# A transformer block on one core: the attention stage's fills of PSUM are dealt anew over the 16 steps of a batch

## The chip, the cores and the metric

The kernel runs on one core of one Trainium2 chip. The metric is device time in microseconds, the median over timed runs. The engines are named as in the profile: PE (TensorE; PEld is its weight load), DVE (VectorE), ACT (ScalarE), POOL (GpSimd) and SP (which issues transfers).

## The reference, cut to what matters

`x` is 16 batches of 256 rows of 128 floats. Four parts follow one another, each on a layer norm of the running `x` and added to it: an element-wise mixing part, a mixture of experts, softmax attention with 16 heads of width 8, and the same mixture of experts again. The change touches the third part alone:

```
qkv = x @ qkv_w.T + qkv_b                      # x: [16, 256, 128], normalised
q, k, v = 16 heads of width 8 each
attn = softmax(q @ k.T * 8 ** -0.5)            # per batch and head: 256 x 256
out = (attn @ v) joined over the heads
x = x + out @ out_w.T + out_b
```

## The kernel before, in words

The attention stage is one loop over the batches, with a *body* for each batch b. A body has 16 *steps* s, and a step is one head out of 16 pairs of head group and row half, two 256-column halves each. In step s of body b the engines do this:

- PE computes a score tile of the next batch b+1 (`score`, rows `ps<-kst,qst`, queries by keys) and the transposed score tile of the batch b itself (`scoreT`, rows `ps<-hlo,kst`), 2 matmuls each, 32 of 128 array rows in each. Both go into pairs of PSUM banks used in turn, so PE may be at most two steps ahead of whoever reads them.
- DVE takes the row maximum of the score tile (`maximum`, L2242). The maxima of b+1 are needed in the next body, where they are subtracted ahead of the exponential.
- ACT takes the exponential of the transposed tile (`exp`, L1606).

Around that, PE has two more kinds of work. `weigh` multiplies probabilities and values (L1258, 8 matmuls on 32 array columns each), once for every half group of four steps, so eight times in a body. And 13 *fills* prepare or finish a batch: each fills one PSUM bank and one other engine then empties it. They are, with the place in the program that writes and the engine that reads: `turn` (transpose of a normalised batch, read by ACT), `QK` (query and key projection of b+2; ACT, then DVE `qk_lo`), `K0`, `Q0`, `K1`, `Q1` (keys and queries stacked by heads, ACT), `values` (value projection of b+1, ACT), `maxima0` and `maxima1` (maxima turned, DVE adds them to the queries into `qst2`), `back0` and `back1` (weighted sums of b-1 turned back, DVE `normalise`), `attn` (the normalised sums turned, ACT `attn_hi`, then DVE `attn_lo`), and `out` (output projection, DVE `add_result`).

All fills share the PSUM banks 6 and 7 by turns. The list `names` of a body, sorted by the table `AT` (fill to step), fixes the turn, and `Body.free` gives the reader of the fill two places earlier: `attn_fill` lets PE wait for that reader before it writes. So a fill's wait depends on which fill stands two places ahead of it in the list and on where its reader stands in the step order of ACT or DVE. Every engine runs its instructions strictly in the order written in its own `attn_body` (PE L1288, ACT L1613, DVE L2276); nothing overtakes a waiting instruction.

Some bodies carry more. Bodies 1, 5 and 9 take the layer norm of a further group of four batches (statistics on DVE in steps 0 and 1, a square root on ACT in step 3 with two table loads, a copy on ACT in step 10). Bodies 5, 9 and 13 also begin the norm for the following mixture of experts. `POSTS` puts extra fills of that second norm and its router into bodies 7, 8, 11, 12, 13, 14 and 15, mostly at steps 6 and 11. Bodies 0, 14 and 15 lack some of the usual fills.

Of the kernel before, what the change touches and what calls it, by code (L numbers as in the profile page):

```python
# [34 lines left out]
def build(nc, x, W_q, W_k, W_v, qkv_w, qkv_b, out_w, out_b, gate_w, gate_b, sh_w1, sh_b1, sh_w2,  # L35
# [50 lines left out]
    with ctx:  # L86
# [302 lines left out]
        class Att:  # L389
# [30 lines left out]
        VARS = {5: 0, 9: 1, 13: 2}  # L420
        STACKS = {"K0": (1, 0), "Q0": (0, 0), "K1": (1, 1), "Q1": (0, 1)}

# [39 lines left out]
        def attention(start, body, end):  # L462
            def names(b, output, ahead, project, turn):
                skip = ((() if output else ("back0", "back1", "attn", "out")) + (() if ahead else ("values", "maxima0"))
                        + (() if project else ("QK", *STACKS)) + (() if turn else ("turn",)))
                base = [(AT[x], 0, x) for x in ORDER if x not in skip]
                return [x for _, _, x in sorted(base + [(s, 1, x) for s, x in POSTS.get(b, {}).items()],
                                                key=lambda f: f[:2])]

            def last_two(b, names):  # L470
                return [reader(x, b) for x in names[-2:]]

            stacks = [x for x in ORDER if x == "QK" or x in STACKS]
            second = ["values"] + stacks[:-1] + ["maxima0", "Q1"]
# [403 lines left out]
        def _(pe):  # L878
# [310 lines left out]
            def stack(body, name, b):  # L1189
                o = attn_fill(body, name)  # L1190
                if name == "K0":
                    pe.wait_ge(Att.qk, b + 1)
# [22 lines left out]
            def score(b, u, s, n):  # L1215
                jp, c, hh = s // 8, s // 4 % 2, s % 4
                if s % 8 == 0 and n == 0:
                    pe.wait_ge(Att.stack, 4 * b + place(f"Q{jp}") + 1)
                if n == 0 and not (isinstance(b, int) and 16 * b + s < 2):
# [74 lines left out]
            def attn_body(b, u, body, output, ahead, project2):  # L1294
                for s in range(16):
                    for n in range(2):
                        if ahead:
                            score(b + 1, 1 - u, s, n)
                        scoreT(b, u, s, n)
                    if output and s in (1, 2):  # L1300
                        weigh(b - 1, 1 - u, 3, s - 1)
                    if s == 1 and output:
                        turn_back(body, b - 1, 0)
                    if s == 2 and project2 and body.split is not None:
                        turn_ahead(body, b + 2)
                    if s == 3:
# [3 lines left out]
                    if s >= 5 and s % 2 == 1:  # L1310
                        weigh(b, u, (s - 5) // 4, (s - 5) // 2 % 2)
                    if s == 5 and ahead:
                        values(body, b + 1)
                    if s == 7 and output:
                        turn_back(body, b - 1, 1)
                    if s == 8 and project2:
                        stack(body, "K0", b + 2)
                    if s == 9 and ahead:
                        maxima(body, b + 1, 0)
                    if s == 10 and output:  # L1320
                        turn_attn(body, b - 1)
                    if s == 12 and project2:
                        stack(body, "Q0", b + 2)
                    if s == 13 and output:
                        out_project(body, b - 1)
                    if s == 14 and project2:
                        stack(body, "K1", b + 2)
                    if s == 15 and project2:
                        stack(body, "Q1", b + 2)
                    if body.post(s, "P"):  # L1330
# [13 lines left out]
            def attn_start(body, body1):  # L1344
# [5 lines left out]
                for s in range(16):  # L1350
                    score(0, 0, s, 0)
                    score(0, 0, s, 1)
                    if s in (4, 6, 8):
                        stack(body1, ("K0", "Q0", "K1")[s // 2 - 2], 1)
                    if s == 12:
                        maxima(body1, 0, 0)
                    if s == 14:
                        stack(body1, "Q1", 1)

# [23 lines left out]
        def _(act):  # L1383
# [233 lines left out]
            def attn_body(b, u, body, output, ahead, project2):  # L1617
                for s in range(16):
                    exp(b, s)
                    if s == 2 and project2 and body.split is not None:  # L1620
                        copy_ahead(body, b + 2)
                    if s == 2 and output:
                        sums_out(b - 1, 1)
# [6 lines left out]
                    if (b, s) == (13, 13):  # L1630
                        post_exp(0)
                    if s == 4 and project2:
                        qk_hi(body)
                    if s == 5 and ahead:
                        values(body, 1 - u)
                    if s == 8 and project2:
                        stack(body, "K0", u)
                    if s == 10 and output:
# [3 lines left out]
                    if s == 12:  # L1642
                        sums_out(b, 0)
                    if s == 12 and project2:
                        stack(body, "Q0", u)
                    if s == 15 and project2:
                        stack(body, "K1", u)
                        stack(body, "Q1", u)
                    if body.post(s, "P"):
# [52 lines left out]
        def _(dve):  # L1702
# [574 lines left out]
            def attn_body(b, u, body, output, ahead, project2):  # L2277
                for s in range(16):
# [20 lines left out]
                    if s == 5 and project2:  # L2299
                        qk_lo(body, b + 2)  # L2300
                    if s == 7 and ahead:
                        negate(b + 1, 0)
                    if s == 8 and output:
                        normalise(body, b - 1, 1)
                    if s == 10 and ahead:
                        maxima(body, 1 - u, 0)
                    if s == 11 and output:
                        attn_lo(body, b - 1)
                    if s == 14 and output:
                        add_result(body, b - 1)  # L2310
                    if s == 15 and output:
                        moments(b - 1)
# [90 lines left out]
```

## Time and profile before

| | us |
|---|---|
| median of 3 timed runs | 857.75 (857.54 to 858.3) |
| profiled execution | 854.39 |
| its span | 852.6 |
| attention bodies 0 to 15 within the span | 342.5 to 631.5 |

| engine | busy us of the span | share |
|---|---|---|
| PE | 689.0 | 81% |
| PEld | 490.0 | 57% |
| DVE | 631.4 | 74% |
| ACT | 536.6 | 63% |
| POOL | 483.6 | 57% |

The profiled execution is one run: its own time lies 1.8 us above its span and 3.4 us below the median. A busy share is an average over stages with different limits, so the attention stage has to be read by itself, body by body. Matmuls are pipelined in the profile: one of 0.28 us may start 0.12 us after the last, so the distance from start to start says what a group of them costs, and not the length of its row.

### The profile page before, as it was taken

How to read it: one execution, taken by the hardware profiler on the slowest of the kernel's cores; microseconds unless marked ns; L12 is line 12 of the kernel's file. 1: busy time of each engine (PE TensorE's matmuls, PEld its weight loads, DVE VectorE, ACT ScalarE, POOL GpSimd, SP SyncE). 2: the span in 40 equal slices, each digit the busy share in tenths (PEclk: the TensorE clock that was granted, in tenths of full speed). 3: DMA queues.
4: the chain of work that ended last, by engine and by line, in shares of the span. 5: the costliest groups of instructions: out<-in, count | busy, mean ns of one | idle time of the engine just before them, and what ended most of it. 6: DMA issues, size and time to landing. Idle time of an engine off the chain costs nothing.

```text
span 852.6 us, 22796 instructions
## 1 busy us (share of the span) xinstructions
PE 689.0 (81%) x7807; PEld 490.0 (57%) x7808; DVE 631.4 (74%) x1403; ACT 536.6 (63%) x1268; POOL 483.6 (57%) x497
## 2 busy tenths in 40 slices
PE   1575499699999717889989989988989949999980
PEld 0343489588988603334434434443448938988980
DVE  6689888477777335889989888887866138888848
ACT  4656854366666323788888888876865436666640
POOL 3997616678773478668047006103677727777740
PEclk9889599899999956799989989998999969999995
DMA  7222300133335111101000000000011312223236
GB/s 195 75 74 31 99 2 2 49 88 86 84 88 68 51 49 38 33 7 36 12 1 2 2 2 2 2 2 1 28 56 55 110 52 84 87 80 90 72 108 199
DMA packets 62745, 46.88 MB, mean 55 GB/s; under 512 B 8771, under 2 KB 57067, under 8 KB 62680
## 3 DMA queue, kind: packets, MB, share of 16 engines
q1 hardware_dynamic: 53592, 28.02, 12.0%
q0 software_dynamic: 9088, 17.98, 8.0%
q8 instruction: 42, 0.69, 0.3%
q14 instruction: 23, 0.19, 0.1%
HBM read 26.76 MB, written 20.13 MB: 55 GB/s over the span
## 4 chain that ended last, share of the span: by engine, by line
PE 57%; DVE 20%; ACT 8%; issue 5%; POOL 5%; DMA 2%; SPq 1%; DVEq 0%; ACTq 0%; POOLq 0%
PE ps L880 30%; PE ps L1024 12%; DVE mx L2242 6%; PE ps L1258 5%; PE ps L1039 3%; POOL rows L830 3%; DVE xres L2139 2%; PE ps L1116 2%; POOL gy L759 2%; PE ps L1271 2%; ACT xn L1395 1%; ACT scratch L1606 1%; DVE hlo L2235 1%; ACT hl L1404 1%; DVE hhi L2229 1%
## 5 line engine op out<-in xcount | busy, mean ns | idle before, releaser
L1482 ACT ACTIVATE h<-ps,b1T 128x256 f32<-128x256 f32 x440 | 172.0, 479 | 56.8 <-PE ps L880 56.8
L2242 DVE TENSOR_REDUCE mx<-ps 128x2 f32<-128x512 f32 x256 | 171.8, 687 | 30.4 <-PE ps L880 29.0
L1606 ACT ACTIVATE scratch<-ps 128x512 f32<-128x512 f32 x256 | 149.4, 604 | 37.4 <-PE ps L880 36.1
L880 PE MATMUL ps<-xg,w1s 128*128 128x256 f16 x936 | 118.0, 277 | 11.5 <-issue 10.0
L1024 PE MATMUL ps<-w2s,hhi 128*128 x1248 | 117.3, 219 | 0.0
L841 POOL DMA_INDIRECT ytok<-yst,didx x78 | 89.6, 1148 | 43.1 <-DVE yst L2073 22.4
L745 POOL DMA_INDIRECT scratch<-rows,tok_i x78 | 91.6, 1174 | 26.8 <-issue 20.4
L1508 ACT ACTIVATE xg<-ps 128x512 f16<-128x512 f16 x78 | 46.6, 597 | 95.3 <-PE ps L1116 95.2
L880 PE MATMUL ps<-kst,qst 32*128 32x256 f16 x512 | 97.6, 290 | 11.0 <-DVE mx L2242 10.9
L880 PEld LDWEIGHTS ps<-xg,w1s 128*128 x936 | 88.4, 99 | 26.0 <-issue 15.6
L2015 DVE SCALAR_TENSOR_TENSOR hlo<-h,hhi 128x1024 f16<-128x1024 f32 x78 | 95.6, 1225 | 2.7
L880 PE MATMUL ps<-hlo,kst 32*128 32x256 f16 x512 | 94.8, 283 | 3.2 <-ACT scratch L1606 2.8
L1024 PEld LDWEIGHTS ps<-w2s,hhi 128*128 128x128 f16 x1248 | 86.2, 98 | 0.3
L1024 PE MATMUL ps<-w2s,hlo 128*128 x624 | 85.9, 219 | 0.0
L1258 PE MATMUL ps<-scratch,vx 128*32 128x256 f32 x1024 | 84.1, 402 | 0.3 <-ACT scratch L1606 0.3
L759 POOL DMA_INDIRECT gy<-ysorted,slot_i x64 | 61.8, 965 | 37.5 <-DMA ysorted<-yst 18.7
L830 POOL DMA_INDIRECT rows<-hl,slot_i x64 | 62.6, 978 | 19.4 <-issue 18.9
L2013 DVE TENSOR_SCALAR hhi<-h 128x1024 f16<-128x1024 f32 x78 | 54.5, 699 | 23.9 <-ACT h L1482 20.6
L776 POOL TENSOR_SCALAR yst<-xres,mean,rstd 128x128 f32<-128x128 f32 x24 | 18.7, 788 | 80.2 <-DVE rstd L2205 80.2
L1039 PE MATMUL ps<-w2f,h 128*128 128x128 f32 x512 | 63.0, 277 | 0.4 <-ACT h L1482 0.4
L2073 DVE SCALAR_TENSOR_TENSOR yst<-ps,b2s 128x256 f32<-128x256 f32 x78 | 33.1, 425 | 38.7 <-PE ps L1024 38.6
L1039 PEld LDWEIGHTS ps<-w2f,h 128*128 128x128 f32 x512 | 59.7, 192 | 1.0 <-ACT h L1482 0.7
(313 smaller groups left out, 1348.6 us busy)
## 6 DMA issues: line engine op xcount, KB each, us to landing
gy<-rows SPq DMA_DIRECT2D x39, 136.0 KB, 2.2
ysorted<-yst SPq DMA_DIRECT2D x39, 128.0 KB, 1.8
h<-in_L_ffn_ew SPq DMA_DIRECT2D x16, 256.0 KB, 3.0
scratch<-ytok SPq DMA_DIRECT2D x16, 256.0 KB, 3.4
xres<-in_L_attn_a_x SPq DMA_DIRECT2D x4, 512.0 KB, 6.0
rows<-hl SPq DMA_DIRECT2D x4, 512.0 KB, 3.1
out_x<-xres SPq DMA_DIRECT2D x4, 512.0 KB, 4.3
scratch<-rows,tok_i POOLq DMA_INDIRECT x78, 2.8
```

What stands on the lines that cost most here:

```text
L745: pool.indirect_dma_start(grow[:, BT * (f % 4) + t, :], None, rows_dram, bass.IndirectOffsetOnAxis(ap=tok_i[:, n:n + 1], axis=0))\
L759: pool.indirect_dma_start(gy[:, f % 4, TOPK * c + k, :], None, y_dram, bass.IndirectOffsetOnAxis(ap=slot_i[:, k, t:t + 1], axis=0))\
L830: pool.indirect_dma_start(region_dram, bass.IndirectOffsetOnAxis(ap=slot_i[:, k, t:t + 1], axis=0), hl[:, t, :], None).then_inc(Post.sent, 16)
L841: pool.indirect_dma_start(ytok_dram, bass.IndirectOffsetOnAxis(ap=didx[:, u, t:t + 1], axis=0), yst[:, u, t, :], None, bounds_check=most, ...
L880: return pe.matmul(o, a, b, start=start, stop=stop)
L1024: last = pe.matmul(YB[u % 2][:, t, :], h[:, u % 2, at:at + P], w, start=(c, k, t) == (0, 0, 0), stop=(c, k, t) == (CH - 1, 2, BT - 1), ski ...
L1039: pe.matmul(YB[q % 2][:, t, :], h32[:, q % 2, at:at + P], w2f[:, c * D:(c + 1) * D], start=(c, t) == (0, 0), stop=False, skip_group_check= ...
L1258: last = pe.matmul(ps[32 * hh:32 * hh + 32, 4 + jp, n * SEQ:(n + 1) * SEQ], vx[:, u, kc, 4 * (2 * jp + n) + hh, :], prb[:, (4 * g + hh) % ...
L1482: last = act.activation(h32[:, u % 2, f], HB[u % 2][:, f], ACT.Gelu_apprx_tanh, bias=b1T[:, ds(e * CH + c, 1)], scale=1.0 / PS)
L1606: act.activation(prb[:, (s // 4 * 4 + (s + 2) % 4) % 8, :], ps[:, s % 2, :], ACT.Exp, scale=HD ** -0.5 / (PS * PS))\
L2015: dve.scalar_tensor_tensor(hlo[:, u, :], h32[:, u, :], XS, hhi[:, u, :], ALU.mult, ALU.subtract)\
L2242: dve.tensor_reduce(mx[:, c, j:j + 5:4], ps[:, 2 + s % 2, :].rearrange("p (n k) -> p n k", n=2), AX_X, ALU.max).then_inc(Att.mx, 1)
```

## The change

The table `AT` gets new steps and a new order, and the three `attn_body` functions are written in that order:

- On PE the eight `weigh` calls stand at odd steps (1, 3, 5, ..., 15), and no fill stands there but `attn` at step 9 (and the extra fills at 9 and 11). The other 12 fills stand at even steps: `back0` at 0, `turn` and `maxima1` at 2, `QK` at 4, `back1` at 6, `Q0` at 8, `maxima0` and `values` at 10, `Q1` and `out` at 12, `K0` and `K1` at 14.
- Queries are stacked ahead of keys: Q0, Q1, K0, K1 in place of K0, Q0, K1, Q1. `score` waits for K0 or K1 where it waited for Q0 or Q1.
- ACT empties one fill a step: its copies for `Q0`, `Q1`, `K0`, `K1` stand at steps 8, 12, 14, 15, `qk_hi` at 5, `attn_hi` at 9, `values` at 11, the two copies of weighted sums (`sums_out`) at 4 and 13.
- DVE has `normalise` at 1 and 7, `qk_lo` at 6, `negate` at 8, `attn_lo` at 10, `maxima` at 3 and 11, `add_result` at 13, `moments` at 14.

```diff
-        AT = {"back0": 1, "turn": 2, "maxima1": 3, "QK": 4, "values": 5, "back1": 7, "K0": 8, "maxima0": 9, "attn": 10,
-              "Q0": 12, "out": 13, "K1": 14, "Q1": 15}
+        AT = {"back0": 0, "turn": 2, "maxima1": 2, "QK": 4, "back1": 6, "Q0": 8, "attn": 9, "maxima0": 10, "values": 10,
+              "Q1": 12, "out": 12, "K0": 14, "K1": 14}
...
# PE, attn_body
-                    if output and s in (1, 2):
-                        weigh(b - 1, 1 - u, 3, s - 1)
-                    if s == 1 and output:
+                    if s in (1, 3) and output:
+                        weigh(b - 1, 1 - u, 3, (s - 1) // 2)
+                    if s >= 5 and s % 2 == 1:
+                        weigh(b, u, (s - 5) // 4, (s - 5) // 2 % 2)
+                    if s == 0 and output:
                         turn_back(body, b - 1, 0)
...
-                    if s == 9 and ahead:
+                    if s == 9 and output:
+                        turn_attn(body, b - 1)
+                    if s == 10 and ahead:
                         maxima(body, b + 1, 0)
-                    if s == 10 and output:
-                        turn_attn(body, b - 1)
+                        values(body, b + 1)
...
# ACT, attn_body
-                    if s == 2 and output:
+                    if s == 4 and output:
                         sums_out(b - 1, 1)
...
-                    if s == 5 and ahead:
-                        values(body, 1 - u)
...
+                    if s == 11 and ahead:
+                        values(body, 1 - u)
...
# DVE, attn_body
-                    if s == 2 and output:
+                    if s == 1 and output:
                         normalise(body, b - 1, 0)
...
-                    if s == 10 and ahead:
+                    if s == 10 and output:
+                        attn_lo(body, b - 1)
+                    if s == 11 and ahead:
                         maxima(body, 1 - u, 0)
-                    if s == 11 and output:
-                        attn_lo(body, b - 1)
```

How the rows move is seen in the order of the instructions, with the semaphore on which each waits. First PE in a full body before, from `maxima0` of step 9 (`ident16,hlo`) over the four score matmuls of step 10 to `attn` (`ident32,h32`) and the scores of step 11:

```order
L880 MATMUL ps<-ident16,hlo 128x128 [waits t_neg,t_attn]
L880 MATMUL ps<-ident16,hlo 128x128 x3
L880 MATMUL ps<-kst,qst 128x256 [waits t_mx]
L880 MATMUL ps<-hlo,kst 128x256 [waits t_prob]
L880 MATMUL ps<-kst,qst 128x256
L880 MATMUL ps<-hlo,kst 128x256
L1279 MATMUL ps<-ident32,h32 128x128 [waits t_attn,t_stack]
L1279 MATMUL ps<-ident32,h32 128x128
```

The same place now: `attn` of step 9, the scores of step 10, `maxima0`, and `values` (`wbT,xT` and `bt,cXS`) directly behind it.

```order
L1279 MATMUL ps<-ident32,h32 128x128
L880 MATMUL ps<-kst,qst 128x256 [waits t_mx]
L880 MATMUL ps<-hlo,kst 128x256 [waits t_prob]
L880 MATMUL ps<-kst,qst 128x256
L880 MATMUL ps<-hlo,kst 128x256
L880 MATMUL ps<-ident16,hlo 128x128 [waits t_neg,t_stack]
L880 MATMUL ps<-ident16,hlo 128x128 x3
L880 MATMUL ps<-wbT,xT 128x128 [waits t_alo]
L880 MATMUL ps<-wbT,xT 128x128 x2
L880 MATMUL ps<-bt,cXS 128x128
```

`values` came from step 5 to step 10, and what it waits for is now `t_alo`, which DVE's `attn_lo` sets. DVE before, from the maximum of steps 9 and 10 over `maxima0`'s addition (`hlo<-ps,qst`) and the maximum of step 11 to `attn_lo` (`xg<-ps,xg`), and on to `add_result`:

```order
L2242 TENSOR_REDUCE mx<-ps 128x2 [waits t_score] x2
L2235 TENSOR_TENSOR hlo<-ps,qst 128x512 [waits t_full]
L2242 TENSOR_REDUCE mx<-ps 128x2 [waits t_score]
L2266 SCALAR_TENSOR_TENSOR xg<-ps,xg 128x256 [waits t_ahi,t_full]
L2242 TENSOR_REDUCE mx<-ps 128x2 [waits t_score] x3
L2270 SCALAR_TENSOR_TENSOR xres<-ps,xres 128x256 [waits t_full]
```

The same stretch of DVE now, where the first row is the maximum of steps 9 and 10:

```order
L2241 TENSOR_REDUCE mx<-ps 128x2 [waits t_score] x2
L2265 SCALAR_TENSOR_TENSOR xg<-ps,xg 128x256 [waits t_ahi,t_full]
L2241 TENSOR_REDUCE mx<-ps 128x2 [waits t_score]
L2234 TENSOR_TENSOR hlo<-ps,qst 128x512 [waits t_full]
L2241 TENSOR_REDUCE mx<-ps 128x2 [waits t_score] x2
L2269 SCALAR_TENSOR_TENSOR xres<-ps,xres 128x256 [waits t_full]
```

`attn_lo` and the addition for `maxima0` have changed places, and both stand behind a maximum that reads the score tile of the step before them in PE's order. Last, PE around step 6 in a body with an extra fill (`ident16,hl`, L965), now:

```order
L880 MATMUL ps<-hlo,kst 128x256
L1271 MATMUL ps<-ident32,h32 128x128 [waits t_oT,t_q2]
L1271 MATMUL ps<-ident32,h32 128x128 x3
L965 MATMUL ps<-ident16,hl 128x128 [waits p_lo,t_qk]
L965 MATMUL ps<-ident16,hl 128x128 x3
```

The extra fill waits for `t_qk`, set by `qk_lo`, as it did before, but `qk_lo` has moved on DVE from step 5 to step 6, and `back1` (L1271) has come from step 7 to just ahead of the extra fill.

## Rows read from the trace of the kernel before

**Rows 1.** Windows, attention stage: span, busy us (instructions) of PE, PEld, DVE, ACT, POOL, clock.

```profile
342.50:631.50 289.00, 267.71 (x3055) 121.55 (x3055) 249.29 (x583) 236.74 (x475) 121.19 (x141) 0.95 0.04 12
```

**Rows 2.** Windows of single bodies: 1, 3, 5 and 8.

```profile
359.90:379.50 19.60, 16.53 (x196) 7.41 (x188) 17.22 (x47) 17.36 (x34) 10.83 (x12) 1.00 0.00 1
...
395.77:411.69 15.92, 15.87 (x196) 7.31 (x188) 14.79 (x33) 13.68 (x29) 9.45 (x11) 1.00 0.12 34
...
427.61:449.17 21.56, 18.51 (x196) 8.10 (x188) 18.01 (x55) 17.88 (x34) 11.12 (x13) 0.84 0.00 1
...
484.50:502.20 17.70, 17.25 (x220) 8.29 (x212) 15.19 (x33) 14.91 (x34) 0.00 (x0) 1.00 0.00 1
```

**Rows 3.** Timeline of PE in body 3: start, us, line, tiles, count.

```profile
395.07 0.28 PE L880 MATMUL ps<-kst,qst 32*128 32x256 f16 x1
...
395.40 0.64 PE L1258 MATMUL ps<-scratch,vx 128*32 128x256 f32 x8
395.97 0.66 PE L1271 MATMUL ps<-ident,h 128*128 128x128 f32 x4
396.56 0.28 PE L880 MATMUL ps<-kst,qst 32*128 32x256 f16 x1
...
396.88 0.64 PE L1258 MATMUL ps<-scratch,vx 128*32 128x256 f32 x8
...
397.78 0.28 PE L880 MATMUL ps<-kst,qst 32*128 32x256 f16 x1
...
398.22 0.40 PE L880 MATMUL ps<-ident,hlo 128*128 128x128 f16 x4
398.55 0.28 PE L880 MATMUL ps<-kst,qst 32*128 32x256 f16 x1
...
401.08 0.28 PE L880 MATMUL ps<-kst,qst 32*128 32x256 f16 x1
...
401.53 0.64 PE L1258 MATMUL ps<-scratch,vx 128*32 128x256 f32 x8
...
409.01 0.61 PE L880 MATMUL ps<-hhi,place 128*128 128x256 f16 x4
409.55 0.28 PE L880 MATMUL ps<-kst,qst 32*128 32x256 f16 x1
```

**Rows 4.** Timeline of DVE in body 3.

```profile
396.98 0.69 DVE L2242 TENSOR_REDUCE mx<-ps 128x2 f32<-128x512 f32 x1 [0.20 <-PE ps L880]
397.59 0.25 DVE L2258 RECIPROCAL rsum<-ps 128x16 f32<-128x16 f32 x1
397.87 0.29 DVE L2260 TENSOR_TENSOR h<-ps,rsum 128x128 f32<-128x128 f32 x1
...
400.78 0.88 DVE L2229 SCALAR_TENSOR_TENSOR hhi<-ps,qkb,hhi 128x256 f16<-128x256 f32 x2
...
405.83 0.68 DVE L2235 TENSOR_TENSOR hlo<-ps,qst 128x512 f16<-128x512 f32 x1
406.42 0.68 DVE L2242 TENSOR_REDUCE mx<-ps 128x2 f32<-128x512 f32 x1
407.02 0.41 DVE L2266 SCALAR_TENSOR_TENSOR xg<-ps,xg 128x256 f16<-128x256 f32 x1
```

**Rows 5.** Timeline of PE, extra fill at step 6 of body 8.

```profile
490.48 0.40 PE L965 MATMUL ps<-ident,hl 128*128 128x128 f16 x4 [0.24 <-DVE hhi L2229]
```

**Rows 6.** Timeline of PE in body 1, a wait of `maxima1`.

```profile
364.32 0.40 PE L880 MATMUL ps<-ident,hlo 128*128 128x128 f16 x4 [1.42 <-DVE h L2260]
```

**Rows 7.** Timeline of ACT in body 1: a table load, and the copy at step 10.

```profile
363.61 1.28 ACT L1553 ACT_TABLE_LOAD   x1
...
373.45 1.06 ACT L1558 ACTIVATE hl<-yst 128x1024 f16<-128x1024 f32 x1
```

**Rows 8.** Windows of 1 us in bodies 1 and 5: PE's busy time and clock.

```profile
363.00:364.00 1.00, 0.00 (x0) 0.00 (x0) 0.95 (x4) 0.98 (x3) 0.00 (x0) 1.00 0.00 0
431.00:432.00 1.00, 0.00 (x0) 0.00 (x0) 0.97 (x6) 0.98 (x2) 0.00 (x0) 0.78 0.00 0
```

More of the change, by code:

```diff
@@ L473, in attention @@
             stacks = [x for x in ORDER if x == "QK" or x in STACKS]
-            second = ["values"] + stacks[:-1] + ["maxima0", "Q1"]
+            second = ["values"] + stacks[:-1] + ["maxima0", "K1"]
             start(Body(-2, 0, stacks, [None, None]),
@@ L1190, in stack @@
                 o = attn_fill(body, name)
-                if name == "K0":
+                if name == "Q0":
                     pe.wait_ge(Att.qk, b + 1)
@@ L1217, in score @@
                 if s % 8 == 0 and n == 0:
-                    pe.wait_ge(Att.stack, 4 * b + place(f"Q{jp}") + 1)
+                    pe.wait_ge(Att.stack, 4 * b + place(f"K{jp}") + 1)
                 if n == 0 and not (isinstance(b, int) and 16 * b + s < 2):
@@ L1353, in attn_start @@
                     if s in (4, 6, 8):
-                        stack(body1, ("K0", "Q0", "K1")[s // 2 - 2], 1)
+                        stack(body1, ("Q0", "Q1", "K0")[s // 2 - 2], 1)
                     if s == 12:
@@ L1357, in attn_start @@
                     if s == 14:
-                        stack(body1, "Q1", 1)
+                        stack(body1, "K1", 1)
             def attn_end(body, b):
@@ L1631, in attn_body @@
                         post_exp(0)
-                    if s == 4 and project2:
+                    if s == 5 and project2:
                         qk_hi(body)
-                    if s == 5 and ahead:
-                        values(body, 1 - u)
                     if s == 8 and project2:
-                        stack(body, "K0", u)
-                    if s == 10 and output:
+                        stack(body, "Q0", u)
+                    if s == 9 and output:
                         attn_hi(body)
@@ L1641, in attn_body @@
                         next_hi(body.group)
-                    if s == 12:
+                    if s == 11 and ahead:
+                        values(body, 1 - u)
+                    if s == 12 and project2:
+                        stack(body, "Q1", u)
+                    if s == 13:
                         sums_out(b, 0)
-                    if s == 12 and project2:
-                        stack(body, "Q0", u)
+                    if s == 14 and project2:
+                        stack(body, "K0", u)
                     if s == 15 and project2:
                         stack(body, "K1", u)
-                        stack(body, "Q1", u)
                     if body.post(s, "P"):
@@ L2298, in attn_body @@
                         maxima(body, u, 1)
-                    if s == 5 and project2:
+                    if s == 6 and project2:
                         qk_lo(body, b + 2)
-                    if s == 7 and ahead:
+                    if s == 7 and output:
+                        normalise(body, b - 1, 1)
+                    if s == 8 and ahead:
                         negate(b + 1, 0)
-                    if s == 8 and output:
-                        normalise(body, b - 1, 1)
-                    if s == 10 and ahead:
+                    if s == 10 and output:
+                        attn_lo(body, b - 1)
+                    if s == 11 and ahead:
                         maxima(body, 1 - u, 0)
-                    if s == 11 and output:
-                        attn_lo(body, b - 1)
+                    if s == 13 and output:
+                        add_result(body, b - 1)
                     if s == 14 and output:
-                        add_result(body, b - 1)
-                    if s == 15 and output:
                         moments(b - 1)
```

18 lines of the change are left out of this document (7 added, 11 removed).

## The prediction

> **What bounds the kernel now.** I read the table of engines and slices first, then windows over the attention stage, then windows of single bodies, then the timelines of PE and DVE in one body. The change touches the attention stage alone, which takes 289.0 us of the span, and there PE is busy 267.7 us, DVE 249.3, ACT 236.7 [rows 1]. The reader should see that no engine is far from full, and that PE is nearest. In a body without extra work, body 3, that is plainer: 15.92 us long, PE busy 15.87 of it, DVE 14.79, ACT 13.68 [rows 2]. I take body 3 for all bodies without extra work.
>
> Then the timeline of PE [rows 3], read from start to start. A step's four score matmuls take 0.32 us (396.56 to 396.88), a `weigh` 0.57 (395.40 to 395.97), `back0` 0.59 (395.97 to 396.56), a transpose such as `maxima1` 0.33 (398.22 to 398.55), a stack 0.54 (409.01 to 409.55). `values` and `out` stream as many columns as a stack, so 0.55. Two steps with no fill between them cost 0.33 for both (395.07 to 395.40), since they lie in different row groups of the array; the other such pair, steps 6 and 7, costs 0.45. PE hardly waits: `maxima1` comes at 398.22, where step 3 began at 397.78 and needed 0.32, so it waited 0.12, for `normalise`, which ended at 397.87 + 0.29 = 398.16 [rows 3, 4]. So PE sets the pace of a plain body, and each wait that PE gets in the new order adds to it.
>
> Two delays are read from the same rows. DVE starts a maximum 0.42 us after PE starts the step's scores (396.56 to 396.98), and PE starts 0.06 us after the DVE instruction it waits for (398.16 to 398.22). A maximum holds DVE 0.61 us (396.98 to 397.59), the addition for `maxima0` has a row of 0.68, `attn_lo` 0.41, `qk_lo` 0.88 for both halves [rows 4].
>
> **The change part by part.** No instruction is added or removed; all DMAs stay. The cost is where PE waits.
>
> *Grouping on PE.* The pairs of steps 0, 1 and 6, 7 are parted, since each step now has a `weigh` or a fill behind it. That loses 0.31 and 0.19 us of overlap. Against it, four pairs of full-array fills now touch (`turn` with `maxima1`, `maxima0` with `values`, `Q1` with `out`, `K0` with `K1`). A stack streams 4 x 256 columns, which at 2.4 GHz is 0.43, and takes 0.54, so about 0.11 belongs to the change of shape around it, and each touching pair saves at most that: 0.44. Net +0.06 a body, over 14 bodies +0.8. The Trainium skill ("TensorEngine Tiling (Array Packing)", Tiling Modes, Key Properties) says that a change of tiling mode drains the array while tiles of one mode run beside each other. The rows agree: 0.33 for two neighbouring steps. By counting drains alone, the new order, with two fewer runs of one mode in a body, would gain 0.2 us a body; the row of the pair shows that the lost overlap is worth more than those drains.
>
> *`values` at step 10.* It waits for `attn_lo`, which stands on DVE behind the maximum of step 10, whose scores PE issued just before. From the start of the scores: 0.42 + 0.61 + 0.41 + 0.06 = 1.50 us. PE is there after the scores and `maxima0`, 0.32 + 0.33 = 0.65. So PE waits at least 0.85. Walking the body from step 0, DVE enters step 10 some 0.3 us late (`qk_lo`, `normalise` and `negate` now stand at steps 6, 7, 8, close together), so up to 1.15. I take 0.95. Queued behind are the scores of step 11 and thus the next maximum and the next exponential: DVE stands idle as well. Even were DVE the bound of the body, it would lose the time from the end of `attn_lo` to its next maximum: 0.06 + 0.55 + 0.42 = 1.03. It holds in bodies 1 to 14: 13.3 us.
>
> *`Q1` at step 12.* It waits for the reader of `maxima0`, the addition at DVE's step 11: 0.42 + 0.61 + 0.68 + 0.06 = 1.77 after the start of step 11. PE arrives after 0.32 + 0.57 + 0.32 = 1.21. Wait 0.56, in the ten bodies 0 to 6, 9, 10, 12: 5.6 us.
>
> *Extra fills at step 11* (bodies 7, 8, 11, 13, 14). There the extra fill takes that wait, and meets it earlier, at 0.32 + 0.57 = 0.89: wait 0.88, five times, 4.4 us.
>
> *Extra fills at step 6* (7, 8, 11, 12). They wait for `qk_lo`, now in the same step: 0.42 + 0.61 + 0.88 + 0.06 = 1.97 against scores and `back1`, 0.32 + 0.59 = 0.91. Wait 1.06, where before it was 0.24 [rows 5]: 4 x 0.82 = 3.3 us.
>
> *Places that stay covered.* `maxima1` at step 2: PE arrives 0.57 + 0.32 + 0.33 after the scores of step 1, `normalise` is done at about 1.35, wait 0.13 as before. `K1`: `add_result` is released at 0.42 + 0.61 + 0.41 + 0.06 = 1.50 from step 13, PE arrives at 1.75. `Q0` behind `qk_lo`: 1.97 against 2.12 from step 6. These cost 0; should DVE be 0.3 late they cost up to 0.2 each, within the range. Scores now wait for K0's copy on ACT at step 14, which ends some 0.5 us ahead of need. Plain bodies thus grow by about 0.06 + 0.95 + 0.56 = 1.6.
>
> *Bodies 1, 5, 9.* `maxima1` waits for `normalise` behind the statistics (1.42 us in body 1 [rows 6]) and stood behind step 3's scores; now it stands ahead of them. `normalise` comes one maximum sooner, near 363.7, but step 3's exponential and the table loads behind it (first at 363.61 [rows 7]) start only after `maxima1` (0.33), the scores (0.45) and the exponential (0.6), near 365.1, 1.4 later. Bounds 0 and 1.5 a body; I take 1.2 for body 1 and 0.6 each for 5 and 9, where PE is late on its own at the lower clock: +2.4. ACT's 1.06 us copy at step 10 [rows 7] now falls beside PE's wait for `attn_lo`; that takes back 0.6 each: -1.9. In body 13 and parts of 5 and 9 PE runs at 1.2 GHz and comes later to its waits, which I put at -1.4.
>
> Sum: 0.8 + 13.3 + 5.6 + 4.4 + 3.3 + 2.4 - 1.9 - 1.4 = 26.5 us. Against the profiled execution's own 854.39 that gives 880.9; it ran 3.4 us under the median, and timed runs are compared at the median, so 857.75 + 26.5 = 884.3.
>
> **The rivals.**
>
> *A, PE's work was the bound and evening it out helps; the new waits are paid by slack.* For it: no instruction is added, and fills at even steps leave the queue steadier. If DVE's 14.79 busy us became the bound, a plain body would fall from 15.92 to between that and DVE's time, about 15.3: 14 bodies x 0.6 = -8, or 849. Against: the wait of `values` is within one step, so nothing ahead of it can be late enough to pay it.
>
> *B, the waits are real but half paid,* by PE arriving late at them (DVE, ACT or PE itself behind by half a microsecond in most bodies). Sum 10 to 16: about 871.
>
> *C, the clock falls too.* Body 5 is 1.96 us longer than body 1 with almost the same work, at a mean clock of 0.84 against 1.00 [rows 2]. PE stood idle for a whole microsecond in both, and in one of them the clock then fell from 2.4 to 1.2 GHz [rows 8]. If the waits at steps 10 and 12 bring that about in 5 to 12 more bodies, that is 10 to 23 us on top: about 900. Against it: half a microsecond to one of waiting among full work is less idle than body 1 has at the full clock. The Trainium skill ("TensorE: Matmul & The Clock Gate", A second HAM failure mode) tells of short idles between groups of matmuls that make the clock swing; in this trace body 3, with its short waits, and body 1, with a long one, kept 1.00, so here the rule is not yet borne out.
>
> *D, the second half pays and the first gains:* the earlier `normalise` spares bodies 5 and 9 the low clock, -2 each, everything else as forecast: 880, within the main case.
>
> **How the numbers follow.** Forecast with D: 0.66, own range 875 to 892. B: 0.15. C: 0.11. A: 0.04. No change within 0.2%, that is 1.7 us, about what a measurement of this kernel can tell: 0.02. Other slower cases: 0.02. The range of 867 to 893 holds the main case and most of B, and leaves out A and most of C. The chance of slower is 0.66 + 0.15 + 0.11 + 0.02 = 0.94, same 0.02, faster 0.04.
>
> **What would show it right or wrong.** Right: plain bodies near 17.5 us; on PE, a wait of 0.8 to 1.1 us ahead of the first `wbT,xT` matmul after `maxima0`, released by DVE's `xg` row (L2265), 14 times; one of about 0.55 ahead of a stack, released by DVE's `hlo` row (L2234); about 1 us ahead of L965 released by `hhi` (L2228) in four bodies; DVE and ACT idle for as long right after; DVE's and ACT's busy times unchanged. Wrong: plain bodies at or below 16 us, DVE's idle waits for PE no longer than before, or a clock below 1.00 in bodies 2, 3, 4 or 6, which would be C. Should PE's waits be there and the body not longer, then PE was not the bound.

## The result, and the profile after

| | median us | runs | mean clock, median | us at 1.2 GHz |
|---|---|---|---|---|
| before | 857.98 (851.14 to 858.85) | 10 | 0.907 to 0.909 | 156 to 160 |
| changed | 911.64 (902.15 to 918.85) | 10 | 0.857 | 261 |

The ratio is 1.0593, 95% interval 1.0544 to 1.0641: slower, as forecast, but by 54 us between the medians where 26.5 were forecast, and outside the stated range of 867 to 893. The clock of before is that of its runs beside the experiments, in four groups. The last column is worked out from what each run records: a mean granted clock of 0.857 over 911.6 us, with 1.0 for 2.4 GHz and 0.5 for 1.2 GHz, is 2 x (1 - 0.857) x 911.6 = 261 us at the lower of the two. The ratio leaves out the two timed runs of the changed kernel that lie more than 1.5% above its fastest (the other eight have a median of 908.35 us, with 253 us at 1.2 GHz), and the profiled run (919.91 us, clock 0.847) is as long as those two, so its bodies are read one by one and not as a sum.

First the page of the changed kernel: engines, and PE's clock in 40 slices of the span (9 is full).

```profile
span 918.1 us, 22796 instructions
...
PE 745.6 (81%) x7807; PEld 506.9 (55%) x7808; DVE 639.8 (70%) x1403; ACT 546.8 (60%) x1268; POOL 482.3 (53%) x497
...
PEclk9998698999999565599866786997675999999995
```

The same line of the kernel before:

```profile
PEclk9889599899999956799989989998999969999995
```

PE executes the same 7807 instructions as before, but is busy 745.6 us where it was 689.0. Busy time that grows with the same instructions is a slower clock. Attention lies in slices 16 to 30 of the changed kernel, and nine of these 15 show 5, 6 or 7; before, it lies in slices 17 to 30, and only the first of them shows 7, the others 8 or 9.

Then windows of single bodies, cut where ACT starts its second stack copy of a body (length, busy us of PE, PEld, DVE, ACT, POOL, then the clock). Bodies 1, 2, 3 and 5 of the changed kernel:

```profile
358.45:386.79 28.34, 27.30 (x183) 10.14 (x182) 17.19 (x44) 18.47 (x33) 9.71 (x11) 0.50 0.01 1
386.79:408.47 21.68, 18.68 (x192) 8.30 (x191) 16.68 (x32) 14.43 (x29) 17.66 (x21) 0.88 0.12 34
408.47:426.14 17.67, 16.27 (x192) 7.57 (x190) 14.88 (x32) 14.21 (x28) 6.31 (x7) 1.00 0.07 20
...
444.24:471.70 27.46, 24.71 (x191) 9.90 (x190) 18.80 (x54) 18.48 (x33) 9.77 (x11) 0.62 0.00 1
```

The windows of [rows 2] are cut at another place of the body, the end of the last stack copy. Cut as here, bodies 1 and 5 of the kernel before are these:

```profile
356.24:375.83 19.59, 16.52 (x192) 7.11 (x188) 17.42 (x46) 17.32 (x34) 8.43 (x10) 1.00 0.03 9
423.72:445.50 21.78, 18.73 (x196) 8.10 (x188) 18.59 (x56) 17.85 (x34) 7.45 (x9) 0.84 0.01 2
```

Body 3, at full clock, takes 17.67 us against 15.92 (with either cut). The prediction had 17.5 for it. Body 2 is the same work at 0.88, and 4 us longer. Body 5 takes 27.46 us at 0.62 against 21.78 at 0.84. Body 1 runs wholly at 1.2 GHz and takes 28.34 us against 19.59, but the clock was down from the start of the stage in this run, through body 0, ahead of every new wait of body 1; a kernel with the same steps 0 to 4 (the one with work ahead of the wait, below) had 24.82 us at 0.79 there. So there are two losses: one in each body at full clock, of the size forecast, and one where the clock is down.

The first is read on PE's timeline of the body at full clock (start, us, line, tiles, count, idle before and who ended it):

```profile
410.03 1.05 PE L880 MATMUL ps<-hhi,place 128*128 128x256 f16 x8
411.33 0.64 PE L1258 MATMUL ps<-scratch,vx 128*32 128x256 f32 x8
...
421.92 0.40 PE L880 MATMUL ps<-ident,hlo 128*128 128x128 f16 x4
423.17 0.34 PE L880 MATMUL ps<-wbT,xT 128*128 128x128 f16 x3 [0.86 <-DVE xg L2265]
...
424.05 0.64 PE L1258 MATMUL ps<-scratch,vx 128*32 128x256 f32 x8
425.50 0.61 PE L880 MATMUL ps<-hhi,place 128*128 128x256 f16 x4 [0.49 <-DVE hlo L2234]
```

`values` waits 0.86 us for `attn_lo`, `Q1` waits 0.49 for the addition of `maxima0`. K0 and K1 together take 411.33 - 0.32 - 410.03 = 0.98 us where two stacks apart take 1.08 [rows 3], so a touching pair saves 0.1. The waits of PE over the whole stage, grouped by who ended them (total, times, longest):

```profile
PE ps L880 <- DVE xg L2265: 10.7, 14, 1.0
PE ps L880 <- DVE h L2259: 6.7, 8, 2.2
PE ps L965 <- DVE hlo L2234: 3.2, 4, 0.8
PE ps L965 <- DVE hhi L2228: 2.9, 3, 1.0
...
PE ps L880 <- DVE hlo L2234: 2.1, 5, 0.5
...
PE ps L880 <- DVE hhi L2228: 1.0, 1, 1.0
```

The first row is `values`, 14 times as forecast; the second is `normalise`, mostly in the bodies with a norm, and was there before. The third is the extra fills at step 11, the fourth and sixth those at step 6, up to 0.8 and 1.0 us long. The fifth is `Q1`: five times, where ten were forecast. Together the four kinds of wait are 19.9 us, where the prediction's waits were 13.3 + 5.6 + 4.4 + 4 x 1.06 = 27.5: in bodies with the low clock PE comes later to its waits (`values` waits 0.58 us in them, `Q1` mostly not at all).

### The profile page after: what moved, and what is told of

The parts are those of the page before. It is cut to its first block, busy times and chain, and to the rows that moved or that the text cites. A ratio compares the mean times of both kernels' runs of the same rounds, so it can differ in the third digit from the quotient of the medians.

```text
span 918.1 us, 22796 instructions
## 1 busy us (share of the span) xinstructions
PE 745.6 (81%) x7807; PEld 506.9 (55%) x7808; DVE 639.8 (70%) x1403; ACT 546.8 (60%) x1268; POOL 482.3 (53%) x497
## 4 chain that ended last, share of the span: by engine, by line
PE 62%; DVE 19%; ACT 6%; issue 5%; POOL 4%; DMA 2%; SPq 1%; DVEq 0%; ACTq 0%; POOLq 0%
PE ps L880 34%; PE ps L1024 11%; PE ps L1258 7%; DVE mx L2241 5%; PE ps L1039 3%; PE ps L1271 2%; DVE xres L2138 2%; PE ps L1116 2%; POOL rows L830 2%; POOL gy L759 2%; ACT xn L1393 1%; DVE hhi L2228 1%; ACT hl L1402 1%; DVE rnorm L1763 1%; DVE hlo L2234 1%
## 5 line engine op out<-in xcount | busy, mean ns | idle before, releaser
L2241 DVE TENSOR_REDUCE mx<-ps 128x2 f32<-128x512 f32 x256 | 174.7, 689 | 95.6 <-PE ps L880 93.5
L1604 ACT ACTIVATE scratch<-ps 128x512 f32<-128x512 f32 x256 | 152.3, 598 | 88.3 <-PE ps L880 85.5
L880 PE MATMUL ps<-kst,qst 32*128 32x256 f16 x512 | 117.9, 323 | 7.7 <-DVE mx L2241 7.5
L880 PE MATMUL ps<-hlo,kst 32*128 32x256 f16 x512 | 117.7, 326 | 1.8 <-ACT scratch L1604 1.8
L1258 PE MATMUL ps<-scratch,vx 128*32 128x256 f32 x1024 | 104.1, 488 | 0.2 <-ACT scratch L1604 0.2
L880 PEld LDWEIGHTS ps<-kst,qst 32*128 32x128 f16 x512 | 29.4, 97 | 94.8 <-issue 46.4
```

The costliest lines, as they stand in the source:

```text
L880: return pe.matmul(o, a, b, start=start, stop=stop)
L1258: last = pe.matmul(ps[32 * hh:32 * hh + 32, 4 + jp, n * SEQ:(n + 1) * SEQ], vx[:, u, kc, 4 * (2 * jp + n) + hh, :], prb[:, (4 * g + hh) % ...
L1604: act.activation(prb[:, (s // 4 * 4 + (s + 2) % 4) % 8, :], ps[:, s % 2, :], ACT.Exp, scale=HD ** -0.5 / (PS * PS))\
L2241: dve.tensor_reduce(mx[:, c, j:j + 5:4], ps[:, 2 + s % 2, :].rearrange("p (n k) -> p n k", n=2), AX_X, ALU.max).then_inc(Att.mx, 1)
```

## The experiments

All ran beside the kernel before. "Us at 1.2 GHz" is the median of each kernel's runs.

| kernel | median us | ratio, 95% interval | us at 1.2 GHz |
|---|---|---|---|
| before, in the four groups of runs | 857.1 to 858.0 | | 156 to 160 |
| values at 11 | 885.84 | 1.0318 (1.0256 to 1.0381) | 206 |
| before + one wait | 861.36 | 1.0036 (1.0007 to 1.0065) | 149 |
| before + two waits | 894.87 | 1.0412 (1.0375 to 1.0449) | 213 |
| changed + work ahead of the wait | 896.33 | 1.0460 (1.0427 to 1.0494) | 191 |
| before + work for two waits | 870.65 | 1.0151 (1.0109 to 1.0193) | 141 |
| first half only | 870.27 | 1.0140 (1.0077 to 1.0203) | 172 |
| second half only | 893.93 | 1.0462 (1.0372 to 1.0552) | 214 |
| first half, maxima1 at 3 | 861.61 | 1.0062 (1.0030 to 1.0094) | 160 |
| both fixes | 878.20 | 1.0219 (1.0177 to 1.0261) | 193 |
| queries first only | 855.91 | 0.9964 (0.9928 to 1.0000) | 156 |
| normalise first | 856.31 | 0.9992 (0.9963 to 1.0021) | 158 |
| pair 3, 4 | 856.66 | 0.9994 (0.9980 to 1.0008) | 161 |
| pairs 3, 4 and 14, 15 | 855.11 | 0.9977 (0.9951 to 1.0003) | 153 |
| four edits together | 859.81 | 1.0035 (1.0003 to 1.0067) | 174 |

### Is it the waits? `values` one step later

```diff
-        ... "maxima0": 10, "values": 10,
+        ... "maxima0": 10, "values": 11,
...
                         maxima(body, b + 1, 0)
+                    if s == 11 and ahead:
                         values(body, b + 1)
```

> The changed kernel with the value projection moved from PE's step 10 to step 11, behind the weigh call. Then it comes to attn_lo 0.32 + 0.33 + 0.32 + 0.57 = 1.54 us after step 10's scores against the 1.50 that attn_lo needs, and Q1 comes 1.76 us after step 11's scores against 1.77: both waits of a plain body go. Theory W (the waits cost their own length and nothing else): a plain body near 16.3 us, the kernel about 20 us faster than the changed one, so about 890. Theory C (the waits also make PE's clock fall to 1.2 GHz, and that is most of the loss): the clock stays up in nearly all bodies as well, and the kernel comes to 860 to 872.

885.84 us: 22 to 26 us faster than the changed kernel (908.35 or 911.64) for one call moved by one step. That is hardly more than theory W's 20, and far from the 860 to 872 of theory C as it was put, though the time at 1.2 GHz went down with the waits, from 253 or more to 206. This run alone does not decide between the two. Body 4 at full clock, and body 5 behind it:

```profile
419.18:435.73 16.55, 16.25 (x192) 7.56 (x190) 14.78 (x32) 14.28 (x28) 0.00 (x0) 1.00 0.01 2
435.73:461.06 25.33, 23.16 (x191) 9.40 (x189) 18.36 (x54) 18.37 (x34) 9.19 (x11) 0.68 0.01 1
```

16.55 against the 16.3 expected: the two waits are gone or nearly so. Body 5 is not cured, 25.33 us at a mean clock of 0.68, so something else keeps it long.

### Waits alone, put into the kernel before

```diff
                         scoreT(b, u, s, n)
+                    if s in (10,) and ahead:        # the other kernel: (10, 12)
+                        pe.wait_ge(Att.mx, 16 * (b + 1) + s + 1)
```

> The kernel before with one wait more in bodies 0 to 14: behind step 10's scores PE waits until VectorE has taken that step's maximum, 0.42 + 0.61 + 0.06 - 0.32 = 0.77 us. Nothing else moves. Theory W: 15 x 0.77 = 11.6 us, about 869.5. Theory C: the clock falls in more bodies than 5, 9 and 13, and the kernel is slower by more than the sum of the waits, 875 or above.

> The same with a second wait of that kind behind step 12's scores: 1.54 us of waiting a body, close to the 1.35 that the changed kernel's plain bodies show. Theory W: 15 x 1.54 = 23 us, about 881. Theory C: as many falls of the clock as in the changed kernel, 895 to 915, and runs that differ by several us among themselves.

One wait a body costs 3.3 us, less than its own sum of 11.6, and brings no more time at 1.2 GHz (149 us). Two cost 37, more than their sum of 23, with 213 us at 1.2 GHz. Nothing was moved in either kernel. So W is wrong in both directions. With one wait a plain body pays in full, 16.78 us against 15.92, so no slack there swallows it, while body 5 is shorter than before, 21.36 us at 0.92 against 21.78 at 0.84. The two profiled runs are 8.9 us apart (863.29 and 854.39) and the medians 3.3, so the wait's price in the whole kernel is known only roughly. Bodies 3 and 5 of the one-wait kernel:

```profile
395.67:412.45 16.78, 15.95 (x193) 7.30 (x188) 14.97 (x33) 13.87 (x29) 12.10 (x14) 1.00 0.14 37
429.24:450.60 21.36, 17.84 (x196) 7.72 (x188) 18.57 (x55) 17.88 (x34) 7.50 (x9) 0.92 0.01 2
```

The second wait does what the first does not. Bodies 2, 3 and 4 of the two-wait kernel, all without extra work:

```profile
387.19:407.79 20.60, 18.95 (x192) 8.02 (x191) 15.37 (x32) 14.15 (x29) 17.13 (x20) 0.83 0.14 37
407.79:426.90 19.11, 17.46 (x192) 7.74 (x190) 14.68 (x31) 14.04 (x28) 3.48 (x4) 0.91 0.06 15
426.90:444.56 17.66, 16.01 (x192) 7.30 (x193) 14.97 (x34) 13.97 (x29) 0.00 (x0) 1.00 0.01 3
```

The same instructions take 17.66 us at the full clock, 19.11 and 20.60 with more and more of a body at 1.2 GHz: a fall costs a plain body 1.5 to 3 us.

### Work in the place of waits

First the changed kernel, with work added directly ahead of its longest wait:

```diff
                 pe.wait_ge(Att.neg, 2 * b + jp + 1)
-                for n in range(2):
+                for n in range(2) if jp or b == 0 else (0, 1, 0, 1, 0, 1):
```

> The changed kernel with the four matmuls of maxima0 done three times over in bodies 0 to 13, so 0.44 us of work more for PE directly ahead of the wait of values, whose end is set by VectorE. The output is unchanged. Theory W: the work lies wholly inside the wait of 0.86 us, the time stays at about 911. Theory C: PE is busier around the wait, fewer falls of the clock, so the kernel gets faster by adding work, 880 to 905.

896.33: adding 0.44 us of matmuls a body made the kernel 12 to 15 us faster (against 908.35 or 911.64), with 191 us at 1.2 GHz in place of 253 or more. A plain body at full clock (body 2) is as long as without the added work, with PE busy 16.73 us of it where it was 16.27, and the wait of `values` has shrunk by what was added:

```profile
381.14:398.82 17.68, 16.73 (x200) 8.01 (x198) 14.87 (x32) 14.21 (x29) 14.52 (x18) 1.00 0.13 31
...
395.85 0.34 PE L880 MATMUL ps<-wbT,xT 128*128 128x128 f16 x3 [0.41 <-DVE xg L2265]
```

Then the counterpart of the two-wait kernel, with matmuls repeated at steps 9 and 12 where that one waits at 10 and 12:

```diff
-                for n in range(2):                                         # maxima
+                for n in range(2) if jp or b == 0 else 5 * (0, 1):
...
-                for n in range(2):                                         # stack
+                for n in range(2) if name != "Q0" or b < 2 else 3 * (0, 1):
```

> The kernel before with matmuls in the place of the two waits of e3: maxima0's matmuls done five times over (16 more of 128 columns, 0.89 us) and Q0's stack three times over (8 more of 256 columns, 0.86 us), 1.75 us a body in 14 bodies, 24.5 us of work. The output is unchanged. Theory C (idle PE brings the clock down): the time at 1.2 GHz stays at that of before, about 156 us, and the kernel comes to 875 to 884, clearly under the 895 of the two waits although it is given more. Theory L (any lengthening brings it down): 893 or more, with 200 us or more at 1.2 GHz.

870.65, which is 24 us faster than the two waits, with 141 us at 1.2 GHz; it came out below even the 875 expected. Two of its plain bodies (4 and 3):

```profile
419.81:437.50 17.69, 17.64 (x216) 8.99 (x215) 14.87 (x34) 13.79 (x30) 0.00 (x0) 1.00 0.01 3
398.37:416.06 17.69, 17.64 (x214) 8.98 (x214) 14.90 (x32) 13.79 (x28) 11.53 (x13) 1.00 0.11 32
```

A body of 17.69 us with PE busy 17.64, beside one of 17.66 with PE busy 16.01 (two waits) and one of 17.67 with PE busy 16.27 (changed): three kernels whose plain bodies are equally long at full clock take 871, 895 and 912 us. Where the clock is full in both kernels, their bodies agree; here is body 11, with extra fills, first with two waits and then with work:

```profile
573.86:593.85 19.99, 18.12 (x226) 8.87 (x226) 16.32 (x33) 15.80 (x34) 0.00 (x0) 1.00 0.01 2
```

```profile
552.49:572.83 20.34, 19.90 (x250) 10.55 (x250) 16.21 (x33) 15.63 (x35) 0.00 (x0) 1.00 0.01 2
```

The 24 us lie in the bodies where the two-wait kernel's clock is down more: in the profiled runs bodies 1, 5 and 11 differ by less than 0.4 us between the two kernels, and each of the other ten from 2 to 13 is 1 to 4 us longer with the waits, 26 us in sum. In windows of half a microsecond over the attention stage, the clock is down in 4 stretches before (31 us in all), in 15 with the two waits (110 us) and in 5 with the work (31 us). A body of this length does not bring the clock down; two waits of PE in it do. Theory L is out.

### Which half of the body

The first half is the change's steps 0 to 4 put into the kernel before; the second-half kernel is the changed one with these put back.

```diff
-        AT = {"back0": 1, "turn": 2, "maxima1": 3, ...      # before
+        AT = {"back0": 0, "turn": 2, "maxima1": 2, ...      # first half only
...
# PE: weigh at 1 and 3, turn_back at 0, maxima at 2; ACT: sums_out at 4; DVE: normalise at 1
```

> The kernel before with only steps 0 to 4 of a body changed: back0 at 0, normalise at 1, maxima1 at 2, weigh at 1 and 3, sums_out at 4. Here maxima1 stands ahead of step 3's scores, so in bodies 1, 5, 9 and 13 the table loads of ScalarE start later (priced in the prediction at 2.4 us in all). Theory S (small): a plain body near 16.2 us, the kernel at 860 to 863. Theory G (the long idle of PE in bodies 1, 5, 9 is what the change makes worse, and the clock falls there for longer and in body 1 too): 868 to 880.

> The changed kernel with steps 0 to 3 put back as before, so values at 10, Q1 and out at 12, K0 and K1 at 14 stay, and the waits of 0.86 and 0.49 us with them. Theory S: nearly all of the changed kernel's loss, 900 or more. Theory G: the waits of the second half and the stall of the group bodies both count, 880 to 895.

12.5 and 36 us. Together that is 49 of the 54, so the halves nearly add. For the first half theory G was right: its body 5 ran 25.43 us at a mean clock of 0.65, where before had 21.78 at 0.84. Its body 1 ran 21.63 at 0.84, where before had kept 1.00; that one says less, since the kernel with only queries ahead of keys, below, also had 0.84 there. Body 5, body 1 and a plain body:

```profile
427.38:452.81 25.43, 23.29 (x186) 8.97 (x180) 18.38 (x55) 17.95 (x34) 7.90 (x9) 0.65 0.00 1
356.73:378.36 21.63, 19.31 (x188) 7.90 (x187) 17.21 (x46) 17.34 (x34) 8.43 (x10) 0.84 0.03 8
397.81:414.28 16.47, 16.39 (x190) 7.41 (x189) 14.90 (x34) 13.78 (x30) 9.94 (x11) 1.00 0.12 33
```

Why is it worse there? The prediction's reason was that `maxima1` had come ahead of step 3's scores. That is one call:

```diff
-        ... "maxima1": 2, ...        # first half only
+        ... "maxima1": 3, ...
...
-                    if s == 2:
+                    if s == 3:
                         maxima(body, b, 1)
```

> The first-half kernel (870.3 us) with maxima1 put back to step 3, behind that step's scores; back0 at 0, normalise at 1, weigh at 1 and 3, sums_out at 4 stay. Theory T (its group bodies lose because maxima1 now holds back step 3's scores, its exponential and the table loads behind it): the loss of 12.5 us is more than halved, 857 to 863. Theory P (what it loses is the parted pair of steps 0 and 1 and the later sums_out): it stays, 866 to 872.

861.61: 8.7 of the 12.5 us gone, theory T, and the time at 1.2 GHz back at 160. ACT's timeline in body 1 shows the mechanism, first with `maxima1` at step 2 (last stack copy of body 0, then the two table loads), then at step 3:

```profile
359.60 0.60 ACT L1592 ACTIVATE qst<-ps 128x512 f16<-128x512 f32 x1
365.86 1.28 ACT L1553 ACT_TABLE_LOAD   x1
367.47 1.28 ACT L1606 ACT_TABLE_LOAD   x1
```

```profile
358.99 0.60 ACT L1592 ACTIVATE qst<-ps 128x512 f16<-128x512 f32 x1
363.28 1.28 ACT L1553 ACT_TABLE_LOAD   x1
364.89 1.28 ACT L1606 ACT_TABLE_LOAD   x1
```

From the copy to the first table load it is 6.26 us in the one and 4.29 in the other (4.31 before): 1.97 us later, where the prediction had 1.4.

### Both fixes together, and what remains

The second-half kernel with `values` at step 11 (both diffs above).

> The changed kernel with steps 0 to 3 as before and values at step 11: what is left of the change is the grouping, the wait for qk_lo in four bodies and the new places of the copies. If the waits and the idle of the group bodies, with the clock that follows from them, are the whole loss: 858 to 867. If something else of the change costs, above 870.

878.20, above 870, the expected sign that something else costs: some 33 of the 54 us are undone, 20 are not. Its plain bodies are 16.5 us long at full clock (411.76 to 428.26 between the stack copies of ACT), 0.6 above before, and the time at 1.2 GHz is 193 us. The 0.6 was read on PE: the scores of steps 0 and 1, still neighbours, took 0.60 us and not 0.33, since DVE was behind; steps 6 and 7 are parted; `Q1` still waits 0.25. Why PE's clock is down 33 us longer in this kernel was not taken apart further. Its waits for `qk_lo` at step 6 stand, and no run removed them alone; but body 5, which has no extra fill at step 6, is long without them. The wait of `maxima1` there and the clock behind it can be set side by side. Before:

```profile
432.76 0.61 PE L880 MATMUL ps<-ident,hlo 128*128 128x128 f16 x4 [2.14 <-DVE h L2260]
...
438.00:440.00 2.00, 2.00 (x26) 0.90 (x19) 1.57 (x3) 1.45 (x5) 2.00 (x4) 0.90 0.00 0
```

With both fixes, body 5 whole and then its parts:

```profile
428.26:453.74 25.48, 22.91 (x191) 9.43 (x189) 18.72 (x54) 18.47 (x33) 9.15 (x11) 0.68 0.01 1
...
437.70 0.61 PE L880 MATMUL ps<-ident,hlo 128*128 128x128 f16 x4 [2.13 <-DVE h L2260]
...
452.00:454.00 2.00, 2.00 (x15) 1.21 (x14) 0.69 (x1) 1.30 (x4) 2.00 (x3) 0.50 0.00 0
```

The wait is as long in both, 2.14 and 2.13 us. The clock goes down in it, about a microsecond ahead of its end before [rows 8], and just at its end here (0.84 in the microsecond up to 438, 1.00 in the one ahead of that). Before, it is back some 6 us after the wait; here it is still down 14 us after it, though PE's rows show it busy. So this part of the loss is no further or longer wait, but a clock that stays down longer behind the same one, and why it does is open.

### Queries ahead of keys, alone

The names K and Q change places at steps 8, 12, 14 and 15 on PE and ACT, and `score` waits for K.

```diff
-        STACKS = {"K0": (1, 0), "Q0": (0, 0), "K1": (1, 1), "Q1": (0, 1)}
+        STACKS = {"Q0": (0, 0), "K0": (1, 0), "Q1": (0, 1), "K1": (1, 1)}
...
-                    pe.wait_ge(Att.stack, 4 * b + place(f"Q{jp}") + 1)
+                    pe.wait_ge(Att.stack, 4 * b + place(f"K{jp}") + 1)
```

> The kernel before with queries stacked ahead of keys and nothing else: the names K and Q change places at steps 8, 12, 14, 15. No wait on PE changes by more than 0.1 us, since a stack of queries and one of keys take PE the same 0.54 us. Both theories: 857 to 860.

855.91, interval up to 1.0000: no loss comes from this part.

### Looking for a version that beats both

```diff
# normalise first: DVE, step 2
-                    if body.var is not None and s == 2:
-                        post_var(body.var)
                     if s == 2 and output:
                         normalise(body, b - 1, 0)
+                    if body.var is not None and s == 2:
+                        post_var(body.var)
```

> The kernel before with normalise put ahead of the second norm's statistics (post_var) in DVE's step 2 of bodies 5, 9 and 13. PE's wait for normalise in bodies 5 and 9 gets 0.7 us shorter (2.14 to about 1.4, as in body 1, where the clock stayed up). Theory C: the clock does not fall there, 2 x 2 us saved and the 0.7 us twice, 853 to 856. Theory W: only the time of the six small instructions, at most 1.4 us, 856.5 to 858.

856.31, no difference that can be measured. In its profiled run the clock did not fall in body 9 but did in body 5, so theory C's saving came half at most.

```diff
# pair 3, 4: PE and DVE
-        "maxima1": 3
+        "maxima1": 4
# and for the second kernel
-        "K1": 14, "Q1": 15
+        "K1": 15, "Q1": 15
```

> The kernel before with maxima1 moved from step 3 to step 4, ahead of QK, on PE and DVE. Step 3 then has nothing behind it, so the scores of 3 and 4 lie next to each other as those of 0 and 1 do, maxima1 touches QK, and its wait of 0.12 us goes. Theory O (PE sets the pace of plain bodies, and neighbouring score steps overlap): 0.4 to 0.5 us less in a plain body, 851 to 855. Theory N (DVE is then the bound, or the pair overlaps only in part): 856 to 859.

> The same and K1 moved from step 14 to step 15, next to Q1, so that the scores of 14 and 15 are neighbours too. Theory O: another 0.3 to 0.4 us in a plain body, 847 to 852. Theory N: DVE, busy 14.8 us of a plain body, takes over, and this kernel is no faster than with the one pair.

856.66 and 855.11. The scores of steps 3 and 4 did lie together, but a plain body stayed at 15.9 us (395.35 to 411.28 between ACT's stack copies), and with both pairs it takes 15.75; the time moved into other steps. Theory N has it as to the time; that DVE then sets the pace, as it supposes, is likely and was not shown. The edits that had given 0.5 to 2.1 us, four of them together:

> The kernel before with four edits together: queries stacked ahead of keys, maxima1 at step 4, the third stack at step 15 beside the fourth, and normalise ahead of post_var. Alone or in pairs they gave 0 to 2.6 us. If they add up: 851 to 854, faster than both kernels. If they spare the same slack: 855 to 857, no difference that can be measured.

859.81, slower than before at 1.0003 to 1.0067, with 174 us at 1.2 GHz. So no version here beats the kernel before by what can be measured; that the falls of the clock, which differ from order to order, are what separates these five kernels is a reading of the last column and was not tested.

## Why the prediction was right or wrong

**What bounds the kernel, PE's prices, the delays: right at full clock.** A plain body at full clock came to 17.67 us where 17.5 was forecast; `values` waited 0.86 (0.95 taken, 0.85 the lower bound), `Q1` 0.49 (0.56), the extra fills 0.8 and 1.0 at most (0.88 and 1.06), a touching pair of fills saved 0.10 (0.11). The late `normalise` that led to 0.95 did not come: DVE entered step 10 in time, so the lower bound was the value. Over the whole stage the waits came to less than forecast, 19.9 us against 27.5 in the profiled run, `Q1`'s in five bodies and not ten.

**Group bodies: the mechanism right, the size too small.** The table loads start 1.97 us later, not 1.4, and undoing that one call gives back 8.7 us in a kernel with nothing else of the second half; 2.4 had been put for it, since the clock's part in these bodies was not counted.

**The clock: the step that failed.** The sum held PE's clock as it was in the trace of before, and even took 1.4 us off for it. Rival C, in which the clock falls too, got 0.11, and its reason against was "half a microsecond to one of waiting among full work is less idle than body 1 has at the full clock". The runs show the opposite for two waits a body. What the clock took of the 53.7 us can only be estimated. The changed kernel has 103 us more at 1.2 GHz (261 against the 158 in the middle of before's groups). A straight line through its twelve runs has 0.26 us for each us at the lower clock; the two waits against the work have 24.2 us for 72, or 0.34; the two-wait kernel's plain body of 20.60 us at 0.83 has 2.94 us for 7.0, or 0.42. So the clock is 27 to 43 of the 53.7 us, and 11 to 27 are left for the waits, the parted pairs and the later table loads, against 26.5 forecast. What is shown without an estimate is that the same body length goes with 871 us where PE is busy and with 895 where it waits, and that work added ahead of a wait gave 12 to 15 us back. The rule in the Trainium skill ("TensorE: Matmul & The Clock Gate", A second HAM failure mode), that short idles between groups of matmuls make the clock swing, was set aside as not borne out by the trace of before; the traces of the changed kernel and of the two waits bear it out, with plain bodies at 0.88, 0.83 and 0.91. Body 3 before, with its single wait of 0.12 us, could not speak against it, and the kernel with one wait a body shows why body-by-body reasoning looked safe: there it does not happen. The new waits are not the cause of all of it: with both fixes the clock is still down 33 us longer than before, in part behind a wait that is no longer than it was, and that part stays open.

**The prices of C.** 10 to 23 us on top were given for 5 to 12 more bodies, 894 to 907 us in all, and the kernel came to 911.64. So C was the right rival and its chance too small; its price of 2 us for a body was too low, as plain bodies of the two-wait kernel lose up to 2.9 us, and body 5 here lasted 5.7 us longer than before.

**The others.** A, that evening PE's work out helps, is excluded by the bodies at full clock. B, half-paid waits, is not what happened: at full clock the waits of a plain body were paid in full, in the kernel with one wait too. Why that kernel's median is only 3.3 us up, and not 11.6, is shown in part: it has 7 us less at 1.2 GHz, and its body 5 is shorter than before. D's saving did not come: bodies 5 and 9 had the low clock for longer.

## What to carry to other kernels

Where PE is near its bound, price a new wait twice: its length by the delays read from the timeline, and then the chance that it takes PE's clock down, for which the trace of before is a poor witness if it has no such waits. For a fill in a shared buffer, look up whose reader frees it and at which step that reader stands. Here a reader in the same step as the writer was a wait of 0.8 to 1.0 us at full clock, and one step apart a wait of 0.5 for `Q1` and none for `K1`, with more work in between. When a profile shows PE busier with the same instructions, read its granted clock before anything else; repeating matmuls in the place of a wait tells whether idleness or length is at fault.

## What the runs showed of the hardware that was not expected

Adding matmuls made a kernel faster: 911.64 (or 908.35) to 896.33 us with 0.44 us more of them in each of 14 bodies. The effect of waits on the clock is not in proportion: one of 0.77 us in a body of 16.8 left the time at 1.2 GHz at 149 us (before: 156), two in one of 17.66 raised it to 213. The clock stays down for unlike times behind like waits: some 6 us and more than 14 behind waits of 2.14 and 2.13 us. And the kernels with more time at 1.2 GHz tend to repeat less well: the runs of before lie within 6 to 10 us in each group, those of the changed kernel within 17.
